# First layer of a graph network: two int16 ranges of counts in turn, block sums in three banks

### What does this kernel compute?

```python
# layer 0: edge_index = [src, dst]
head = entity_emb[edge_index[0]]
tail = entity_emb[edge_index[1]]          # sorted by dst
att_scores = sigmoid(concat([head, relation_emb[edge_type]]) @ att_w + att_b)
aggr_emb = segment_sum(att_scores * tail, edge_index[0], num_segments=12500)
x = layernorm(x + tanh(aggr_emb @ W_w.T + W_b))
# layers 1 to 3: x[src] (weighted in 2 and 3) summed at dst, added to x, layernorm again
```

### What was edited?

The range becomes two int16 ranges used in turn, in the room of the old one. An empty entry holds 4096 (`NONE`), and the evacuation of a transpose subtracts it. The transposes read the int16 bits as bf16, with a bf16 identity. A block's counts, once one pair of banks for both edge types and one VectorE addition, are now two halves in a ring of three banks, with two additions. The transposes and the key sums have one bank each instead of two, the placed rows and the messages share a bank, and so the placing waits for the message copy of the slot before. `paired_slots` and `parts_of` replace the slot plan: blocks of a segment and zones of the one before stand in the same slots, one after the other by turns. The clearing of a zone writes 256 words per partition instead of 512.

```diff
+def paired_slots(block_cost, zone_cost, zones_per, slots_n, first):
+
+    work = []
+    for s_ in range(NS0 + 1):
+        blocks = list(range(SEGS0[s_], SEGS0[s_ + 1])) if s_ < NS0 else []
+        zones = [1 + z * len(blocks) * 9 // (10 * zones_per) for z in range(zones_per if s_ else 0)]
+        for i, b in enumerate(blocks):
+            work += [(zone_cost, False) for at in zones if at == i] + [(block_cost[b], True)]
+        work += [(zone_cost, False) for at in zones if at >= len(blocks)]
+    per = sum(cost for cost, _ in work) / (slots_n - 4 - first)
     blocks, zones = [0], [0]
-    b = z = 0
-    spent = 0.0
+    i, spent = 0, 0.0
     for n in range(slots_n):
-        due = per * (n + 1 - first)
-        while spent < due and z < segs_n * zones_per and b and z < zones_per * (seg_of[b - 1] + 1) and \
-                (b == blocks_n or seg_of[b] != seg_of[b - 1]) and b == blocks[-1]:
-            z += 1
-            spent += zone_cost
-        while spent < due and b < blocks_n and (b == 0 or seg_of[b] == seg_of[b - 1] or
-                                                (z == zones_per * seg_of[b] and b == blocks[-1])):
-            b += 1
-            spent += block_cost[b - 1]
+        b, z = blocks[-1], zones[-1]
+        while i < len(work) and spent < per * (n + 1 - first):
+            cost, is_block = work[i]
+            if not is_block and z % zones_per == 0 and (zones[-1] < z or blocks[-1] < SEGS0[z // zones_per + 1]):
+                break
+            if is_block and b == SEGS0[SEG_OF0[b]] and SEG_OF0[b] >= 2 and zones[-1] < zones_per * (SEG_OF0[b] - 1):
+                break
+            spent, i, b, z = spent + cost, i + 1, b + is_block, z + (not is_block)
         blocks.append(b)
         zones.append(z)
-    assert b == blocks_n and z == segs_n * zones_per
+    assert blocks[-1] == len(SEG_OF0) and zones[-1] == NS0 * zones_per
     return blocks, zones
...
-BLOCK0_END, ZONE0_END = slots(SEG_OF0, [0.13 * k * d + 0.24 * d for (_, k), d in zip(BLOCKS[:NB0], ROWS_OF)],
-                              1.3, NU, NT0, 8)
+BLOCK0_END, ZONE0_END = paired_slots([k * (0.25 + 0.05 * d) + 0.2 * d + 0.3 for (_, k), d in zip(BLOCKS[:NB0], ROWS_OF)],
+                                     1.0, NU, NT0, 8)
+assert all(sum(k for _, k in BLOCKS[a:z]) * P + NONE < 32640 for a, z in zip(SEGS0, SEGS0[1:]))
+
+
+def parts_of(n):
+
+    blocks, units = range(BLOCK0_END[n], BLOCK0_END[n + 1]), range(ZONE0_END[n], ZONE0_END[n + 1])
+    steps = max(len(units), 1)
+    for i in range(steps):
+        yield (blocks[i * len(blocks) // steps:(i + 1) * len(blocks) // steps], units[i] if units else None,
+               units[i + 1] if i + 1 < len(units) else None)
...
-        win = big[:, 0:2 * WD * T]
+        win = [big[:, p * WD * T:(p + 1) * WD * T] for p in range(2)]
...
-        ps_m = ps[:, 2 * BK:2 * BK + GC * F]
-        ps_pair = [ps[:, (3 + 2 * p) * BK:(5 + 2 * p) * BK] for p in range(2)]
-        ps_tr0 = [ps[:, (3 + p) * BK:(4 + p) * BK] for p in range(2)]
-        ps_s = [ps[:, (5 + p) * BK:(6 + p) * BK] for p in range(2)]
+        ps_m = ps[:, GE:GE + GC * F]
+        ps_s = ps[:, 2 * BK:3 * BK]
+        ps_tr0 = ps[:, 3 * BK:3 * BK + BK // 2]
+        HALVES = 3
+        ps_half = [ps[:, (4 + p) * BK:(5 + p) * BK] for p in range(HALVES)]
...
-        win_x = win.rearrange("p (s x) -> p s x", s=T)
+        win_x = [w.bitcast(BF16).rearrange("p (s x) -> p s x", s=T) for w in win]
...
-                act.copy(at_sb[u % 2][:, 0:w], ps_tr0[u % 2][:, 0:w]).then_inc(at_done, 1)
+                act.activation(at_sb[u % 2][:, 0:w], ps_tr0.bitcast(I16)[:, 0:w], ACT.Identity,
+                               bias=nones[:, 0:1]).then_inc(at_done, 1)
 
             def clear0(u):
-                i = u % NU * 4
-                at = win[:, i * P:min(i + 4, T) * P]
-                act.copy(at, zero_c[:, :].to_broadcast([P, at.shape[1]])).then_inc(cleared0, 1)
+                s_, i = u // NU, u % NU * 4
+                at = win[s_ % 2][:, i * WD:min(i + 4, T) * WD]
+                act.copy(at, nones[:, 1:2].to_broadcast([P, at.shape[1]])).then_inc(cleared0, 1)
 
             code = 0
             for n in range(NT0):
-                act.wait_ge(bt_done, n + 1)
-                if n:
-                    act.wait_ge(m_done, n)
-                kw = rows_of((G00 + n) * GC)
-                act.copy(bts[0:kw, :], ps_bt[0:kw, :]).then_inc(bts_done, 1)
-                for u in range(ZONE0_END[n], ZONE0_END[n + 1]):
-                    turned(u)
-                    clear0(u)
                 if n == 2:
                     act.wait_ge(codes_done, 1)
                     for k in range(NTAB):
                         act.wait_ge(scat[k], 16)
+                if ZONE0_END[n + 1] > ZONE0_END[n]:
+                    turned(ZONE0_END[n])
+                    clear0(ZONE0_END[n])
+                for i, (blocks, u, after) in enumerate(parts_of(n)):
+                    if n >= 2:
+                        code = codes_up_to(code, blocks[-1] if blocks else BLOCK0_END[n])
+                    if i == 0:
+                        act.wait_ge(bt_done, n + 1)
+                        if n:
+                            act.wait_ge(m_done, n)
+                        kw = rows_of((G00 + n) * GC)
+                        act.copy(bts[0:kw, :], ps_bt[0:kw, :]).then_inc(bts_done, 1)
+                    if after is not None:
+                        turned(after)
+                        clear0(after)
                 if n >= 2:
                     code = codes_up_to(code, BLOCK0_END[n + 1])
...
             def block_sums0(b):
                 c, parts = BLOCKS[b]
-                s_ = SEG_OF0[b]
                 pe.wait_ge(lo0_done, c // GC + 1)
                 pe.wait_ge(blk0_done, b + 1)
-                if b >= 2:
-                    pe.wait_ge(d0_add, b - 1)
-                if s_:
-                    pe.wait_ge(s_add, NU * s_)
                 w = ROWS_OF[b] * T
-                for k in range(parts):
-                    r = (c + k) % BR
-                    for t in range(2):
+                for t in range(2):
+                    h = 2 * b + t
+                    if h >= HALVES:
+                        pe.wait_ge(d0_add, h - HALVES + 1)
+                    for k in range(parts):
+                        r = (c + k) % BR
                         q = (r * 2 + t) * P
-                        last = pe.matmul(ps_pair[b % 2][:, t * BK:t * BK + w], lo0[:, q:q + P],
+                        last = pe.matmul(ps_half[h % HALVES][:, 0:w], lo0[:, q:q + P],
                                          blk0[:, r * DT:r * DT + w], start=(k == 0), stop=(k == parts - 1),
                                          skip_group_check=True)
-                last.then_inc(blk0_sum, 1)
+                    last.then_inc(blk0_sum, 1)
 
             def turn(u):
                 s_, i = u // NU, u % NU
                 if i == 0:
-                    pe.wait_ge(d0_add, SEGS0[s_ + 1])
-                if u >= 2:
-                    pe.wait_ge(at_done, u - 1)
+                    pe.wait_ge(d0_add, 2 * SEGS0[s_ + 1])
+                if u:
+                    pe.wait_ge(at_done, u)
                 for k in range(min(4, T - 4 * i)):
-                    last = pe.transpose(ps_tr0[u % 2][:, k * P:(k + 1) * P], win_x[:, 4 * i + k, :], ident[:, :])
+                    last = pe.transpose(ps_tr0.bitcast(BF16)[:, k * P:(k + 1) * P], win_x[s_ % 2][:, 4 * i + k, :],
+                                        ident_b[:, :])
                 last.then_inc(at_ps, 1)
 
             def key_sums(u):
                 pe.wait_ge(at_done, u + 1)
                 if i == 0:
                     pe.wait_ge(xb_in[s_ % 2], (s_ // 2 + 1) * 32)
-                if u >= 2:
-                    pe.wait_ge(s_add, u - 1)
+                if u:
+                    pe.wait_ge(s_add, u)
                 w = min(4, T - 4 * i) * P
-                pe.matmul(ps_s[u % 2][:, 0:w], xb[s_ % 2], at_sb[u % 2][:, 0:w], start=True, stop=True).then_inc(s_sum, 1)
-
-            for n in range(NT0):
+                pe.matmul(ps_s[:, 0:w], xb[s_ % 2], at_sb[u % 2][:, 0:w], start=True, stop=True).then_inc(s_sum, 1)
+
+            def place_keys(n):
                 kw = rows_of((G00 + n) * GC)
                 pe.wait_ge(same_done, n + 1)
                 if n:
-                    pe.wait_ge(bts_done, n)
+                    pe.wait_ge(msg_done, n)
                 for k in range(GC):
                     p = n % 2 * GC + k
                     last = pe.matmul(ps_bt[0:kw, k * P:(k + 1) * P], oh[:, p * WD:p * WD + kw], same[:, p * P:(p + 1) * P],
                                      start=True, stop=True)
                 last.then_inc(bt_done, 1)
-                for u in range(ZONE0_END[n], ZONE0_END[n + 1]):
-                    turn(u)
-                    if u > ZONE0_END[n]:
-                        key_sums(u - 1)
+
+            for n in range(NT0):
```

(90 more changed lines are left out.)

### What did one profiled run look like?

One profiled execution on the slowest core, in us unless ns is written; L12 is line 12 of the kernel. 1 busy time (PEld: TensorE's weight loads), 2 busy tenths in 40 slices (PEclk: granted clock), 3 DMA queues, 4 the chain that ended last, 5 costly groups with the idle time before them and its releaser, 6 DMA issues. The chain is left out here.

```text
span 11645.4 us, 155715 instructions
## 1 busy us (share of the span) xinstructions
PE 8829.3 (76%) x43289; PEld 6204.9 (53%) x43290; DVE 8077.5 (69%) x21294; ACT 6175.3 (53%) x13915; POOL 7735.8 (66%) x6869
## 2 busy tenths in 40 slices
PE   3778888888888345666666677888888677888888
PEld 2444444445445334555555556655567556655567
DVE  7777777777776465555555677777776777777776
ACT  3656665556555254444333476655554676655543
POOL 4677788888888666666666456666665556666664
PEclk6567677777777556777777688899998788999998
DMA  6333333333333411111111111111111111111111
GB/s 144 31 46 35 35 37 37 38 37 38 38 38 38 90 24 24 24 24 24 24 23 22 30 25 23 24 25 25 25 23 21 33 23 24 25 24 25 25 23 28
DMA packets 635471, 385.98 MB, mean 33 GB/s; under 512 B 444354, under 2 KB 551156, under 8 KB 633361
## 3 DMA queue, kind: packets, MB, share of 16 engines
q0 software_dynamic: 437376, 242.62, 17.5%
q1 hardware_dynamic: 193436, 130.00, 4.3%
q10 hardware_dynamic: 3814, 3.37, 0.1%
HBM read 271.32 MB, written 104.16 MB: 32 GB/s over the span
## 5 line engine op out<-in xcount | busy, mean ns | idle before, releaser
L809 POOL DMA_INDIRECT mem<-xt,mem x4875 | 4618.7, 947 | 2844.2 <-issue 1273.3
L1156 PE MATMUL ps<-mem 128*128 128x294 f32 (+7 forms) x6750 | 2672.7, 496 | 1316.0 <-DVE mem L1726 750.0
L730 POOL DMA_INDIRECT table<-mem,idx x1925 | 3002.6, 1560 | 808.6 <-issue 540.0
L1726 DVE TENSOR_TENSOR mem<-mem,ps 128x294 f32 (+4 forms) x4416 | 2394.5, 542 | 1649.9 <-remote 1023.1
L951 ACT ACTIVATE mem<-iota_f,mem 128x128 f32<-128x128 f32 x4500 | 1413.7, 390 | 2537.1 <-remote 1075.0
L1156 PEld LDWEIGHTS ps<-mem 128*128 128x128 f32 (+1 forms) x6750 | 1173.1, 193 | 1981.1 <-issue 1723.0
L1709 DVE TENSOR_SCALAR mem<-ps,mem 128x294 f32<-128x294 int16 (+7 forms) x4050 | 2056.8, 510 | 0.0
L930 ACT COPY mem<-zero_c 128x564 f32<-128x564 f32 (+1 forms) x1428 | 994.3, 732 | 884.7 <-remote 503.8
L1174 PEld LDWEIGHTS ps<-mem,xs 128*128 128x128 f32 x6664 | 1206.0, 202 | 330.3 <-issue 219.4
L1174 PE MATMUL ps<-mem,xs 128*128 128x188 f32 x6664 | 1315.7, 338 | 51.2 <-issue 46.3
L1469 DVE TENSOR_TENSOR mem<-mem,ps 128x588 f32 (+3 forms) x1172 | 1055.6, 901 | 224.6 <-PE ps L1014 105.8
(11 more groups left out here) (184 smaller groups left out, 8926.1 us busy)
## 6 DMA issues: line engine op xcount, KB each, us to landing
mem<-xt,mem POOLq DMA_INDIRECT x4875
mem<-key_rows SPq DMA_DIRECT2D x385, 160.0 KB
table<-mem,idx POOLq DMA_INDIRECT x1925
table<-mem POOLq DMA_DIRECT2D x3, 6304.0 KB
mem<-table SPq DMA_DIRECT2D x42, 448.0 KB, 5.2
xt<-xs SPq DMA_DIRECT2D x9, 896.0 KB
w_d<-mem SPq DMA_DIRECT2D x2, 1562.5 KB, 12.4
mem<-in_x_dram SPq DMA_DIRECT2D x185, 12.0 KB
```

The source lines that it names most:

```text
L730: pool.indirect_dma_start(out=tables[i % NTAB][:, :], out_offset=bass.IndirectOffsetOnAxis(ap=idx[:, i % (IDXS * GC):i % (IDXS * GC) + 1], ...
L809: pool.indirect_dma_start(out=gbuf[:, o:o + F], out_offset=None, in_=xt[l][:, :], in_offset=bass.IndirectOffsetOnAxis(ap=src_q[q % 2].bitc ...
L1156: last = pe.matmul(ps_d[b % PSD][:, 0:w], lo_l[:, r * P:(r + 1) * P], blk_l[:, r * DT:r * DT + w], start=(k == 0), stop=(k == parts - 1))
L1726: ins = v.tensor_tensor(at, at, new, ALU.add)
```

### How long did it take before?

| | before |
|---|---|
| time, median of 2 | 10325.76 us |
| span of the profiled execution | 11645.4 us |
| POOL busy in the span | 7735.8 us (66%) |
| PE busy | 8829.3 us (76%) |
| DVE busy | 8077.5 us (69%) |
| ACT busy | 6175.3 us (53%) |
| scatters of layer 0 (L730) | 1925, from 111.8 to 3841.4 us |
| idle of POOL before them | 540.0 us "issue", 226.4 us for ACT L884, 23.7 us for a DMA |

### Did it help?

The edit cost 1.7% of the run time.

The kernel after takes 10504.44 us (median of 2 runs), against 10325.76 us: 178.7 us more, a ratio of 1.0174 with a 95% interval of 1.0145 to 1.0204. It is slower, though by less than 2%, where a gain of 170 us was forecast.

A forecast was written before the change was run, and what follows sets the result against it. Layer 0's scatters, one in 1.86 us at best, were taken as the bound, with about 150 us to win. A profiled gain of about 110 us, 170 without the profiler, gave 10325.76 - 170 = 10155 us, range 9970 to 10350.

The forecast's parts named there:

- At 1.86 us a scatter, only about 150 of 3730 us can be won under the profiler: Layer 0: at the pace from 2200 to 2800 us, all 1925 scatters take 3581 us, leaving about 150 us to win.
- the 110 us counted on within it: Layer 0: profiled gain from evened slots, shorter clearing and transposes, less VectorE's extra work; about 110 of the possible 150 us.
- The median is 1320 us below the profiled span, and if the scatters share in that, the chain binds more without the profiler: Layer 0: without profiling, scatters may run faster and the engines' chain count for more, so the gain is about 170 us.
- VectorE pays about 350 us, still under GpSimd's time: Count additions: two for one cost 0.33 us more over 1172 blocks; VectorE goes from 446 to about 500 of 600 us.
- the way to slower that the prediction named as strongest: Layer 0 slots: VectorE's 350 us and the shared bank make a serial chain; 0.4 us in 385 slots, 150 us, 10480 us.
- The clearing falls by 230 us, the transposes by 300: ScalarE clears half the words, 840 x 622 ns falling by 230 us; TensorE's 542 us of transposes, single-pass bf16, by 300.
- The single banks and the placing that waits lengthen the chain a little: Within a slot of layer 0: single banks and the placing's wait for the message copy lengthen the chain a little, unsized.

### Why was the prediction wrong?

Layer 0 runs in 385 slots of five scatters. A segment is a run of blocks that share one range of counts, and a flush empties that range in 25 zones, each with a key sum (a matmul of TensorE) and its addition on VectorE. The change put the flush of one segment beside the blocks of the next.

The largest cause that a run prices, 79 of the 179 us, is a load in SyncE's queue, which the diff doesn't touch. SyncE loads the tails' rows of each new segment, and must first wait for the last key sum of the flush two segments back. The old plan had ended that flush long before. The new plan ends it in the slot just ahead, so the wait became real (166.5 us of SyncE's time from 400 to 3900 us, none before), and the load of the next slot's keys, without which VectorE can't start the slot, stands behind it in the same queue. VectorE then sat idle some 3 to 6 us about once per segment, 122.5 us in all in that stretch. With that load put one slot later and nothing else changed the kernel took 10425.14 us instead of 10504.44, and the slot of a segment's first block fell from 12.41 to 8.96 us.

The Trainium skill says on its page "DMA: Bandwidth & Descriptors", in "Anatomy of one DMA — SWDGE (gpsimd) path", that a semaphore wait is spent on the issuing sequencer, before the dispatch. This case agrees, for SyncE: the key row was issued 0.05 us after the issue of the held load ended.

The second cause is the single bank for the key sums. At the end of layer 0, where slots hold zones alone, a zone takes 2.04 us, against 1.30 us before the change and 1.18 us with two banks for these sums. The last 35 slots grew from 325 to 366 us, and fell to 328 with two banks. TensorE and VectorE take turns on the one bank: the next sum overwrites the columns that VectorE still reads. The Trainium skill, page "PSUM — Partial Sum Buffer", section "PSUM bank collisions raise a hardware error", asks that engines be kept apart by semaphores per bank and not per address. The kernel's wait does that too, and no run here shows what a collision does.

The third part, some 60 us in the middle of layer 0, has no run of its own. A rival for it that wasn't tested is VectorE. Its additions of counts take 303.8 us more than before, and a split of each addition in two, put into the kernel before, accounts for only 59.6 us of that; these 59.6 us cost that kernel 44.8 us. The other 244.2 us are additions that got slower on the int16 range, and no run took them away. The traces speak against VectorE as the main part: with the load moved, the slots that don't start a segment or follow such a slot keep their 9.50 us though VectorE is busy for 7.75 us of them instead of 6.86, and in the long slots behind a segment's first its additions take 3.63 us instead of 4.98. Which cause holds these 60 us stays open.

Step by step:

- **"At 1.86 us a scatter, only about 150 of 3730 us can be won under the profiler" held as a bound, and the 110 us counted on within it failed.** This was the first term of the sum, the gain from putting zones and blocks into the same slots, and it is the step that failed: the kernel after shows nothing of it. Away from the starts of segments its slots take 9.43 us, against 9.50 before, where five scatters take 9.24. Making the slots even had 0.26 us a slot to win.
- **"The median is 1320 us below the profiled span, and if the scatters share in that, the chain binds more without the profiler" was wrong.** The execution after that was profiled took 10508.16 us, with a span of 10506.5. The profiler adds nothing to speak of. The 1320 us lie in that one execution, behind layer 0: from the last scatter to the end it took 7804.0 us, where a kernel that differs from it in one addition took 6476.6. The 60 us that the sum added for this, from 110 to 170, had no ground.
- **"VectorE pays about 350 us, still under GpSimd's time" came near in size by luck.** Its additions rose from 1055.6 to 1359.4 us, 303.8 us more. But the reason given, 0.33 us more for each addition made into two, doesn't hold: split in the kernel before, a pair of 392 elements takes 1.06 us in the mean against 1.01 for one of 784, and all of them 59.6 us more. The rest are additions that take up to twice as long on the int16 range, which the prediction didn't have. That VectorE's time is covered by GpSimd's doesn't hold either, as those 59.6 us cost 44.8 us. VectorE was in the way to slower that the prediction named as strongest; how much of the loss it carries isn't shown.
- **"The clearing falls by 230 us, the transposes by 300" was half right.** A clearing fell from 622 to 393 ns, 840 x 229 ns = 192 us. The transposes fell from 542.2 us for 3430 to 403.8 us for as many in the run with the load moved, 138 us. No run shows what either was worth: from 2200 to 2800 us TensorE is busy 62.6 us less and ScalarE 40.2 us less, and fewer scatters are done.
- **"The single banks and the placing that waits lengthen the chain a little" mis-sized one term.** With one bank for the key sums a zone takes 0.74 us longer than before where zones stand alone at the end, and some 36 us came back there with two. The placing's wait for the message copy was small, 43.4 us in 108 waits; giving the messages a bank of their own by taking one from the halves of the blocks' counts, on top of the load moved, brought the time from 10425.14 to 10552.80 us.
- **Nothing in the sum asked what waits on the order of segments.** That term, taken as nothing without a reason, was worth 79 us.

With the load moved, about 100 us are left over the kernel before. The last 35 slots hold 39 of them, nearly all of which the single key-sum bank explains. The middle holds some 60, and the slot behind a segment's first, 11.74 against 9.40 us over 29 segments, makes 68 by itself; the segment's first slot is shorter than before. It follows a slot that the plan must leave light, and it holds up to 5 zones. TensorE is busy for 9.60 us of it, against 6.21 before, and VectorE for 7.96 against 8.57. A cap on a slot's work, at 1.2 times the mean, brought it to 11.01 us, but the other slots rose from 9.50 to 9.63 and the time stayed within its interval; two key-sum banks brought it to 10.97. How much of it is the single bank, the slower additions, the three banks where the halves had four, or the plan wasn't settled. A kernel with two banks for the sums and three for the halves wasn't tried, nor one with the new plan on f32 ranges.

### What carries over to other kernels?

When a plan of work is changed so that two stages overlap, go through every queue for waits that the old order made free, those in loads too, which the diff leaves alone: here one was worth 79 us, and moving it by one slot was enough. A load that waits stands ahead of all loads behind it, so the ones needed soonest go first. Before a span and a median are compared, check in which stage they differ. And an experiment that is to price a cost must be checked for carrying it: the split additions were taken for 303.8 us of VectorE's time, and the trace of that run has 59.6.

### What did the runs show that I had not expected?

- Three banks for halves of a block's sums beat two clearly. With the load moved and the third taken for the messages the time rose by 128 us, and with it taken for the key sums by 36 us, though the second bank for the sums took away 225 us of TensorE's waits. In both the first 60 slots grew alike, from 646 to 695 and 692 us.
- Splitting an addition in two costs VectorE little, as the second starts before the first ends: 59.6 us over 1172 blocks. But a stage whose scatters alone need 9.24 of 9.50 us a slot passed on three quarters of it, 44.8 us.
- The same additions are not equally long on the int16 range. Of 700 with 392 elements 158 took over 900 ns and the others at most 632, the same 158 in three kernels; on an f32 range none took over 625.
- TensorE's granted clock rose from 0.74 to 0.81 of full speed between 2200 and 2800 us, with its busy time down from 511.3 to 448.7 us, while the stage got longer.
